# Attention projections re-dealt over a group's slots, rope addition and rounding one slot behind, engine queues written out slot by slot

**Profiler page.** How to read it: one execution, slowest core, us unless ns; L and a number is a source line. 1 busy time by engine, 2 the same in 40 slices (tenths; PEclk the granted TensorE clock), 3 DMA queues, 4 the chain that set the end, 5 groups by cost and what they waited for, 6 DMA issues and landing times.

```text
span 966.3 us, 14280 instructions
## 1 busy us (share of the span) xinstructions
PE 820.8 (85%) x3712; PEld 644.7 (67%) x3712; DVE 605.5 (63%) x1484; ACT 521.4 (54%) x1274; POOL 527.1 (55%) x425
## 2 busy tenths in 40 slices
PE   6888788887978888888988799888888797878887
PEld 3666676775757766666767677667676575657666
DVE  4757566664856474665747484746666475757676
ACT  3355655555565565655555655565555556656431
POOL 2454937374645745384636555482737464564664
PEclk9998999899999999899989999999999999989999
DMA  9735435362545346452537244543546254536501
GB/s 343 222 101 151 115 99 138 107 177 65 144 138 139 78 109 174 115 146 69 137 119 192 48 121 143 147 109 91 135 122 174 65 132 121 148 80 159 136 12 54
DMA packets 125591, 122.58 MB, mean 127 GB/s; under 512 B 10240, under 2 KB 92800, under 8 KB 123520
## 3 DMA queue, kind: packets, MB, share of 16 engines
q1 hardware_dynamic: 125568, 122.31, 46.8%
HBM read 78.23 MB, written 44.04 MB: 127 GB/s over the span
## 4 chain that ended last, share of the span: by engine, by line
PE 26%; POOL 25%; issue 20%; DVE 17%; ACT 10%; DMA 1%; DVEq 1%; POOLq 0%; SPq 0%; ACTq 0%
POOL ptlo L1001 10%; PE bank L443 9%; PE bank L445 7%; PE bank L444 7%; POOL ropeA L990 7%; POOL qklo L995 5%; ACT prob L766 3%; ACT prob L775 3%; DVE bank L1162 2%; POOL wqkvlo L982 2%; DVE ropeB L1146 2%; DVE ropeB L1148 2%; ACT ctxhi L897 2%; DVE prob L1176 1%; DVE ropeA L1144 1%
## 5 line engine op out<-in xcount | busy, mean ns | idle before, releaser
L1001 POOL TENSOR_TENSOR ptlo<-ptraw,pthi 128x512 fp32r<-128x512 f32 x160 | 202.3, 1293 | 105.5 <-ACT pthi L780 105.5
L990 POOL TENSOR_TENSOR ropeA<-ropeA,ropeB 128x512 f32<-128x512 f32 x80 | 103.2, 1290 | 177.3 <-DVE ropeB L1148 177.1
L443 PE MATMUL bank<-hThi,wqkvhi 128*128 128x512 f32 (+1 forms) x448 | 177.8, 397 | 1.4 <-DVE hTlo L1304 1.0
L445 PE MATMUL bank<-hThi,wqkvlo 128*128 128x512 f32 (+1 forms) x448 | 174.1, 389 | 0.0
L444 PE MATMUL bank<-hTlo,wqkvhi 128*128 128x512 f32 (+1 forms) x448 | 174.1, 389 | 0.0
L443 PE MATMUL bank<-wohi,ctxhi 128*128 128x512 f32 x256 | 113.2, 442 | 59.0 <-DVE ctxlo L1354 59.0
L751 ACT ACTIVATE qkhi<-ropeA 128x512 fp32r<-128x512 f32 x80 | 50.5, 631 | 199.9 <-POOL ropeA L990 199.9
L766 ACT ACTIVATE prob<-bank,negmax 128x128 f32<-128x128 f32 (+3 forms) x256 | 131.3, 523 | 47.4 <-DVE negmax L1162 47.1
L995 POOL TENSOR_TENSOR qklo<-ropeA,qkhi 128x512 fp32r<-128x512 f32 x80 | 103.3, 1292 | 62.7 <-ACT qkhi L751 62.7
L1354 DVE TENSOR_TENSOR ctxlo<-bank,ctxhi 128x256 fp32r<-128x256 f32 x128 | 48.4, 420 | 131.4 <-ACT ctxhi L897 131.4
L1162 DVE CUSTOM_DVE_ANT_0 bank<-bank,const 128x128 f32<-128x128 f32 (+3 forms) x256 | 116.9, 510 | 13.1 <-PE bank L445 12.6
(11 more groups left out here) (148 smaller groups left out, 1506.8 us busy)
## 6 DMA issues: line engine op xcount, KB each, us to landing
turned<-prob SPq DMA_DIRECT2D x256, 128.0 KB, 2.5
ptraw<-turned SPq DMA_DIRECT2D x64, 512.0 KB, 3.8
rawq<-in_Wq SPq DMA_DIRECT2D x8, 1024.0 KB, 5.6
rawo<-in_Wo SPq DMA_DIRECT2D x8, 1024.0 KB, 7.4
turned<-prob SPq DMA_DIRECT2D x128, 64.0 KB, 1.8
ptraw<-turned SPq DMA_DIRECT2D x32, 256.0 KB, 3.0
rawo<-in_wmod SPq DMA_DIRECT2D x2, 1024.0 KB, 9.8
ptraw<-in_wmod SPq DMA_DIRECT2D x2, 1024.0 KB, 9.7
```

Of the source, the lines that this page charges most:

```text
L443: nc.tensor.matmul(out, whi, xhi, start=start, stop=False)
L445: return nc.tensor.matmul(out, wlo, xhi, start=False, stop=stop)
L990: nc.gpsimd.tensor_tensor(ropeA[:, q, :], ropeA[:, q, :], ropeB[:, q, :], ALU.add).then_inc(s_rot, 1)
L1001: nc.gpsimd.tensor_tensor(ptlo[:, j, :], ptraw[i % 2][:, j, :], pthi[:, j, :].bitcast(F32), ALU.subtract).then_inc(s_ptlo, 1)
```

**Timings so far.**

- median of three runs: 970.34 us (969.73 to 976.41)
- profiled execution: 968.45 us, its span 966.3 us
- busy over the span: PE 820.8 us (85%), DVE 605.5 (63%), POOL 527.1 (55%), ACT 521.4 (54%)
- granted TensorE clock, mean: 0.963
- chain that ended last: PE 26%, POOL 25%, issue 20%, DVE 17%, ACT 10%, DMA 1%
- one group in the loop, 413.5 to 519.4 us: 105.9 us

**Computes.**

```python
h = layernorm(x) * (1 + ca) + sa
q, k, v = h @ Wq + bq, h @ Wk + bk, h @ Wv + bv      # 32 q heads, 8 k heads, 8 v heads of 128
q, k = rope(q, pos), rope(k, pos)                    # [x1*cos - x2*sin, x1*sin + x2*cos]
probs = softmax(causal(q @ k.T / sqrt(128)))         # 4 q heads share a k and a v head
x = x + ga * ((probs @ v) @ Wo + bo)
h = layernorm(x) * (1 + cb) + sb
x = x + gb * (h @ base_w.T + base_b + 2 * top2_experts(h))   # 8 experts of rank 16
```

**Modification.** Q1 to Q3 come ahead of V in the order of items, and the items are dealt 2, 1, 2, 1 over the slots i = 0 to 3 (Q2 and Q3; V; K and Q0; Q1) where they were 1, 2, 2, 1. The rope products stay in the slot of the projection; the addition on GpSimd, the rounding on ScalarE and the subtraction on GpSimd move to the next slot (`behind`). V is copied, turned and split within its slot. The order of calls is then written per slot for each engine: TensorE's fills of projection work between scores, values and output; ScalarE's exponents, normalisations and the rounding of the context; GpSimd's subtractions and weight splits; VectorE's maxima, transposes, context subtraction and ropes. The part ahead of the loop is reordered to suit. The amount of work is the same.

```diff
@@ -33,16 +33,15 @@
 TRI = [0, 1, 3, 6, 10]
 ITEMS = 2 + R
 ROPES = 1 + R
-K_, V_ = 0, 2
-QS = [1, 3, 4, 5]
+K_, V_ = 0, 5
+QS = [1, 2, 3, 4]
 LORA_PAD = 256
 NM = B * NT
 VECTORS = 6
 MPAD = P // KT
 
-SPLIT_AT = {(0, 1): [0, 1], (0, 2): [2, 3], (0, 3): [4, 5]}
-
-FILLS = [(0, 2, 2), (2, 4, 2), (2, 4, 2), (0, 2, 2)]
+SPLIT_AT = {(0, 1): [0, 1], (0, 2): [2], (0, 3): [3, 4], (1, 0): [5]}
+
 BLOCK = 32
 NB = P // BLOCK
 WO_ORDER = [0, 1, 2, 3]
@@ -257,17 +256,19 @@
                 if last and (b == 1 or i >= 2):
                     return []
                 if i >= 2:
-                    return [(g + 1, b, k) for k in ((K_, QS[0]) if i == 2 else (V_,))]
+                    return [(g + 1, b, k) for k in ((K_, QS[0]) if i == 2 else (QS[1],))]
+                gn, bn = (g, 1) if b == 0 else (g + 1, 0)
+                return [(gn, bn, k) for k in ((QS[2], QS[3]) if i == 0 else (V_,))]
+
+            def behind(g, b, i, last):
+
+
+                if i == 3:
+                    return [] if last else [(g + 1, b, K_), (g + 1, b, QS[0])]
+                if i == 2 or (last and b == 1):
+                    return []
                 gn, bn = (g, 1) if b == 0 else (g + 1, 0)
                 return [(gn, bn, k) for k in ((QS[1],) if i == 0 else (QS[2], QS[3]))]
-
-            def late(g, b, i, last):
-
-                if i == 2 and not (last and b == 1):
-                    return ((g, 1) if b == 0 else (g + 1, 0)) + (QS[3],)
-                if i == 3 and not last:
-                    return (g + 1, b, QS[0])
-                return None
 
             def exists(n, last):
 
@@ -512,17 +513,11 @@
 
                     u = unit(g, b)
                     if k == K_:
-                        pe.wait_ge(s_rope, u * ROPES - 1)
+                        pe.wait_ge(s_rope, u * ROPES)
                     elif k == QS[0]:
-                        pe.wait_ge(s_rope, u * ROPES)
-                    elif k == V_:
-                        pe.wait_ge(s_rope, u * ROPES + 1)
-                    elif k == QS[1]:
-                        pe.wait_ge(s_rope, u * ROPES + 2)
-                    elif k == QS[2]:
-                        pe.wait_ge(s_vlo, u + 1)
+                        pe.wait_ge(s_vlo, u)
                     else:
-                        pe.wait_ge(s_rope, u * ROPES + 3)
+                        pe.wait_ge(s_rope, u * ROPES + (k - 1))
 
                 def vector_rows(v):
 
...
@@ -688,16 +682,27 @@
                             scores(*nxt, h)
 
                     score(0)
+                    if i == 1:
+                        fill(2)
                     score(1)
                     fill_rows(turn_low, i - 1)
-                    fill(FILLS[i][0])
-                    score(2)
-                    score(3)
-                    fill(FILLS[i][1])
+                    if i == 3:
+                        fill(2)
+                    if i != 1:
+                        score(2)
+                    if i == 0 or i == 2:
+                        score(3)
+                    fill((4, 2, 6, 0)[i])
                     fill_rows(linear, i - 1)
                     values(g, b, i, range(0, i + 1))
+                    if items and items[0][2] == V_:
+                        turn_v(items[0][0], items[0][1], item_bank[V_])
+                    if i == 1:
+                        score(2)
+                    if i == 1 or i == 3:
+                        score(3)
                     fill_rows(experts, i - 1)
-                    fill(FILLS[i][2])
+                    fill(4)
                     fill_rows(low_rank, i)
                     if second:
                         rows = i + 1
@@ -706,8 +711,6 @@
                     else:
                         rows = 0 if last and i == NT - 1 else None
                     output(g, b, i, rows)
-                    if items and items[0][2] == V_:
-                        turn_v(items[0][0], items[0][1], item_bank[V_])
                     if last and bc_before(*following(g, b, i)[1:]) > bc_before(b, i) and (b, i) != (B - 1, NT - 1):
                         broadcast(b, i)
 
...
@@ -910,23 +923,65 @@
                                 act.wait_ge(s_acc, g * SLOTS + 1)
                             nc.scalar.activation(wo["hi"][:, h, :], rawo[:, h, :], ACT.Copy).then_inc(s_wohi, 1)
 
-                    if left:
-                        qk_high(*left)
+                    if i == 1:
+                        next_weights()
                     for j in range(i + 1):
                         pt_high(g, b, i, j)
-                    for h in range(R):
-                        wo_high(h)
                     if second and i >= 1:
                         low_high(i - 1)
-                    if exists(nxt, last):
+                    if i == 0:
+                        exp(0)
+                        next_weights()
                         for h in range(R):
-                            exponent(*nxt, h)
-                        for h in range(R):
-                            normalise(*nxt, h)
-                    next_weights()
+                            wo_high(h)
+                        exp(1)
+                        ctx_high()
+                        exp(2)
+                        exp(3)
+                        high(0)
+                        norm(0)
+                        norm(1)
+                    elif i == 1:
+                        high(0)
+                        exp(0)
+                        exp(1)
+                        if items:
+                            v_copy(items[0][0], items[0][1], item_bank[V_])
+                        ctx_high()
+                        if items:
+                            v_high(items[0][0], items[0][1], item_bank[V_])
+                        if last and b == 0:
+                            act.wait_ge(t_mod, 1)
+                            repeat(0)
+                        high(1)
+                        norm(0)
+                        norm(1)
+                        exp(2)
+                        exp(3)
+                    elif i == 2:
+                        exp(0)
+                        exp(1)
+                        exp(2)
+                        next_weights()
+                        norm(0)
+                        exp(3)
+                        norm(1)
+                        ctx_high()
+                    else:
+                        next_weights()
+                        high(0)
+                        ctx_high()
+                        exp(0)
+                        exp(1)
+                        norm(0)
+                        norm(1)
+                        exp(2)
+                        high(1)
+                        exp(3)
+                    norm(2)
+                    norm(3)
                     if last and more and 0 < bc_before(b, i) < bc_before(*following(g, b, i)[1:]):
                         repeat(bc_before(b, i))
-                    ctx_high()
                     if second:
                         gate_exp(i)
                     if last and (b, i) in ((0, 1), (0, 2)):
@@ -943,15 +998,6 @@
                         modulate_rows(0)
                     if second:
                         modulate_rows(i + 1)
-                    if items and items[0][2] == V_:
-                        v_copy(items[0][0], items[0][1], item_bank[V_])
-                        v_high(items[0][0], items[0][1], item_bank[V_])
-                    elif items:
-                        qk_high(*items[0])
-                    if last and (b, i) == (0, 0):
-                        act.wait_ge(t_mod, 1)
-                        act.wait_ge(s_vtr, G * B)
...
@@ -1060,26 +1106,55 @@
                     qk_low(0, 1, k)
 
                 def slots(g, b, i, last):
-                    items = ahead(g, b, i, last)
-                    left = late(g, b, i, last)
-                    if left:
-                        qk_low(*left)
-                    for j in range(i + 1):
-                        pt_low(g, b, i, j)
-                        if j == 0 and (b, i) == (0, 0):
-                            w = WO_ORDER[WO_POOL]
-                            pool.wait_ge(s_wohi, g * R + (WO_POOL + 1))
-                            nc.gpsimd.tensor_tensor(wo["lo"][:, w, :], rawo[:, w, :], wo["hi"][:, w, :].bitcast(F32),
-                                                    ALU.subtract).then_inc(s_wolo_pool, 1)
+                    left = behind(g, b, i, last)
+
+                    def turn_left(k):
+                        if k < len(left):
+                            rotate(*left[k])
+
+                    def low(k):
+                        if k < len(left):
+                            qk_low(*left[k])
+
+                    def next_weights():
+                        for k in ([] if last else SPLIT_AT.get((b, i), [])):
+                            wlow(g + 1, k)
+
+                    def wo_low():
+                        w = WO_ORDER[WO_POOL]
```

(163 more changed lines are left out.)

**Outcome.** Change in run time: -10.5%.

The changed kernel takes 871.52 us (median of four runs, 865.52 to 872.95); the kernel before takes 971.47 us in the same comparison. The ratio is 0.895, 95% interval 0.890 to 0.901. The profiled execution's span is 871.2 us, against 966.3.

A forecast was written before the change was run, and what follows sets the result against it. TensorE was taken to come first, 91.3 of a group's 105.9 us busy, with only its idle time winnable. Waits of 20 + 39 + 8 = 67 us, taken as 64, gave 970 - 64 = 906 us, range 866 to 960.

The forecast's parts named there:

- the named waits: TensorE's waits for ctxlo, ptlo and qklo, together 118.4 us of the span; 67 us of them to be won, 64 taken.
- The wait for the context: TensorE waiting for ctxlo, the low part of the context: expected to fall from 59 to about 20 us.
- that for ptlo: TensorE waiting for the low part of the probabilities: expected to fall from 37.7 to about 30 us.
- The wait for qklo: TensorE waiting 21.7 us for projected keys and queries: should go, about 20 us, with Q2 and Q3 projected two slots ahead.
- the context comes early because rope waits no longer stand ahead of its rounding: ScalarE's and GpSimd's rope waits, 199.9 and 177.1 us: inputs mostly ready one slot behind, so context rounding no longer queues behind them.
- busy time stays: TensorE in the loop: 91.3 of a group's 105.9 us busy, work unaltered, only the 14.6 us idle winnable.
- nothing is lost elsewhere: Whole kernel: of the 67 us won from the three TensorE waits, 64 us taken as gain.
- The feared way: GpSimd rope additions ahead of ptlo subtractions delay the values by 1.29 us each; ends at 986 us; slower 0.14.

**Why the prediction was right, and which terms were off.**

**The main cause.** The gain comes from TensorE no longer standing still in the loop for operands that other engines prepare: with no work taken away, its idle time fell from 14.6 to 2.6 us in a group and the group from 105.9 to 89.8 us (the other 4.1 us are the clock, below). Two steps made most of that, and the second pays only behind the first. First, the rope additions come a slot behind the products and early in GpSimd's queue, and ScalarE's roundings of their sums come early too, so that little of what TensorE needs soon queues behind a wait for them. Second, the context is rounded ahead of the normalisations. With the items dealt anew and the additions a slot behind, but every queue in the regular order of the kernel before and the additions late in it, the kernel took 1000.6 us (one execution); with the additions and their roundings early as well, 954.9; with the context ahead besides, 898.8; with the rest of the written-out order, 871.5. The kernel before takes 968 to 973 us in these comparisons.

**That the named waits carry the gain: right.** The prediction summed three waits of TensorE, 118.4 us: for ctxlo, the low part of the context, for ptlo, that of the probabilities, and for qklo, that of the projected keys and queries. They fell by 91.8 us to 26.6; the prediction had 67. The wait for the context fell by 55.2 us where 39 were predicted, and that for ptlo by 14.9 where 8 were. The wait for qklo went entirely (21.7 us; 20 were predicted), which fits the reason given, that Q2 and Q3 are projected two slots ahead: it is also absent with the new dealing kept and only the rope additions put back into their old slot. What the dealing does to the time by itself was not tried.

**That the context comes early because rope waits no longer stand ahead of its rounding: half right.** The prediction put the fall of the context wait down to the freed ropes alone and did not name the place of the rounding in the queue. With the ropes freed and the context still behind the normalisations, the kernel took 954.9 us and waited 98.1 us for the context, more than the 59.0 of the kernel before; moving the context ahead besides took the wait to 51.9 us and won 56 us. So the place does it, but only where the ropes are freed. Moving the context ahead in the kernel before made it slower by some 80 us (1058.3 us, 1.083 of the kernel before): the context wait fell to 20.1 us, but waits for ptlo and qklo rose from 59.4 to 143.4 us together. Putting the rope additions back into the slot of the products, with all else as changed, gave 1017.7 us and 130.2 us of waiting for ptlo. The early context without freed ropes is a loss; freed ropes without the early context, with the new dealing, are a gain of 1.3 per cent; together they are one of 7.1.

**That busy time stays: wrong.** The prediction counted 91.3 us of busy TensorE per group as fixed. It became 87.2 us with the same 406 matmuls, as the granted clock rose from 0.97 to 1.00; over the span busy time fell by 23.4 us (820.8 to 797.4), a quarter of the gain, and had no term. What it looks like, in the timeline of TensorE before the change:

```profile
390.71 0.39 PE L444 MATMUL bank<-hTlo,wqkvhi 128*128 128x512 f32 x1
390.94 0.39 PE L445 MATMUL bank<-hThi,wqkvlo 128*128 128x512 f32 x1
394.54 0.79 PE L443 MATMUL bank<-wohi,ctxhi 128*128 128x512 f32 x1 [3.21 <-DVE ctxlo L1354]
395.13 0.63 PE L444 MATMUL bank<-wolo,ctxhi 128*128 128x512 f32 x1
395.55 0.63 PE L445 MATMUL bank<-wohi,ctxlo 128*128 128x512 f32 x1
395.98 0.63 PE L443 MATMUL bank<-wohi,ctxhi 128*128 128x512 f32 x1
```

and in the windows view of the 5.8 us behind the wait:

```profile
394.50:400.30 5.80, 5.76 (x14) 4.53 (x15) 2.64 (x5) 1.67 (x3) 2.56 (x3) 0.50 0.20 76
```

After 3.21 us of waiting for the context, matmuls start 0.42 to 0.43 us apart, at a granted clock of 0.50, the lower of the two levels (1.2 of 2.4 GHz); ahead of the wait it is 0.23 us. TensorE: Matmul & The Clock Gate in the Trainium skill, section "What's actually happening", says that the clock has these two states and is set by how busy the engine has lately been. The runs agree: over all the kernels here the granted clock of a group in the loop was 0.98 to 1.00 where it took 90 to 96 us, 0.94 to 0.97 at 102 to 108 us, and 0.89 to 0.94 at 109 to 121 us, and the longer groups are those with more idle time. At 0.23 us each the 14 matmuls of that window would have taken some 3.2 us (an estimate from these rows), so the wait of 3.21 us cost about 2.6 us more behind it. Not every wait does: with the ropes freed and the context ahead (898.8 us), four of the twelve waits of about 2.4 us in six groups were followed by matmuls at the lower level, the others not.

**That nothing is lost elsewhere: wrong, by about 20 us.** The prediction took 64 of its 67 us as gain. TensorE's idle time outside the three waits rose from 27.1 to 47.2 us. Sum of the three parts: 91.8 + 23.4 - 20.1 = 95.1 us, the difference of the spans. Of the 20.1 us, 14.7 are in the last group, which took 127.7 instead of 117.4 us: there TensorE waits longer for rows of the expert layer that VectorE normalises (7.0 us instead of 1.7), for VectorE's products with the gates (6.0 instead of 1.6) and for V's copy (3.9 instead of none), and the clock is 0.88 instead of 0.94. The kernel of 898.8 us, whose VectorE keeps the regular order with the rows' statistics at the old place, took 115.3 us there; the one with the written-out order and the rope additions put back took 127.8. That the statistics' place is the reason was not tried by itself. So the forecast of 906 us was some 34 us too long, with errors that partly cancel: the waits fell by 25 us more than forecast and 23 us of busy time were left out, against 20 us lost elsewhere. The rest is the 3 us that the forecast took off its sum, and that the medians differ by 99 us where the profiled spans differ by 95.

**The feared way, that additions ahead of the ptlo subtractions make the values late: did not come.** The prediction's way to a slower kernel was that GpSimd, held up by late rope products, would take the subtractions for ptlo later. The wait for ptlo fell to 22.8 us; GpSimd takes the products a slot later now and waited 30.1 us for them instead of 177.1. Such a delay did come when the additions went back into the slot of the products: GpSimd waited 213.7 us for them, and TensorE 130.2 us for ptlo.

**What stays open.** The last 27 us, from 898.8 to 871.5, were not taken apart: TensorE's scores and V's transposes behind the values in slot 1, V's split within its slot, and the finer order of the other queues change together. The loop won 5.4 us in each group there (95.5 to 90.1) and the last group lost 12.4 us, and the context wait of about 2.4 us in each of two slots per group is gone, which fits the cover behind the values; that is a reading of two traces and not an experiment. Nor was the new dealing tried without the additions a slot behind, or the additions early without ScalarE's roundings early.

**What to carry to other kernels.**

Where several engines with queues in order feed one another every iteration, look for the wait at the head of a queue first: an instruction that waits there delays what stands behind it, whether related or not (130.2 us of TensorE waiting for ptlo behind rope additions here), so try to take an operand that goes through three engines one iteration behind, and early in its queues. Then move the urgent step forward, and see that the work which covers it on TensorE does not come to stand ahead of it in another queue; the same step moved by itself lost some 80 us here, where the whole reordering won about 100. Count idle time of TensorE at more than its length where the granted clock falls after it.

**What was not expected of the hardware.**

How much of a reordering's price is the clock: per group, the same matmuls (405 or 406 in the trace) were busy for 87.2 us at a granted clock of 1.00, 91.3 at 0.97 and 97.1 at 0.90. Of the 29.8 us by which a group with the context behind the softmax was longer than in the changed kernel (119.6 and 89.8 us), 9.9 us were slower matmuls and not waiting.
